# Two dense mixtures of experts replaced by routed ones, in a kernel unrolled from four streams

## The edit

Both mixtures become routed. The attention mixture still projects all 8 queries of a token, stores them in DRAM and gathers the two chosen ones back by row; scores, softmax and contexts are made for two heads instead of eight. Contexts, and later the normalised tokens, are scattered into DRAM, sorted by expert (a region per expert, slots counted by a product with a triangular matrix). A set of 4 groups is then worked off in tiles of 128 rows, 28 tiles for the heads' output and 36 for the experts: each tile loads its rows and its expert's weights, and writes its result to DRAM, from where each token gathers its two rows. The feed-forward products are plain float32. All gathers and scatters are indirect transfers issued by GpSimd, of 108 or 128 rows each: 30 for a group and 26 of padding for a set. Everything is unrolled from four streams (tokens, attention, mixture, experts), in one order for all engines that a small model with written-in costs and lags for TensorE's pieces fixes.

The diff, cut to its core:

```diff
+TILE = 128
+REGION = 2048
+SETS = [4, 4, 4, 4]
+FIRST = [sum(SETS[:s]) for s in range(len(SETS))]
+SET_OF = [s for s, n in enumerate(SETS) for _ in range(n)]
+NSET = len(SETS)
...
+def pairs_of(s, experts):
+
+    return -(-((2 * SETS[s] * GT + experts * (TILE - 1)) // TILE) // 2)
+
+
+APAIRS = [pairs_of(s, EA) for s in range(NSET)]
+FPAIRS = [pairs_of(s, EF) for s in range(NSET)]
...
+A_PIECES = [(1.4, 0), (1.4, 0), (1.4, 0), (1.4, 0), (1.4, 2), (2.4, 1.5), (1.4, 0), (1.4, 0), (1.4, 0), (2.4, 1.5),
+            (1.4, 0), (1.4, 0), (1.4, 0), (2.4, 1.5), (1.4, 1), (2.4, 1.5), (1.0, 2), (2.6, 1.5), (0, 4)]
...
+def z_pieces(s):
+
+    return ([(0, 12)] + [p for _ in range(APAIRS[s]) for p in ((0.3, 1.5), (0.9, 1.5))]
+            + [p for _ in range(SETS[s]) for p in ((0, 5), (0, 5), (0.7, 3), (1.2, 2), (0.6, 5))]
+            + [(0, 15)] + [p for _ in range(FPAIRS[s]) for p in ((0.5, 1.5), (0.9, 1.5), (0.9, 1))]
+            + [p for _ in range(SETS[s]) for p in ((0, 4), (0, 4))])
...
+    clock, order = 0.0, []
+    while True:
+        open_ = [(r, stream) for stream in "ZMAT" if at[stream] < len(pieces[stream])
+                 for r in [ready(stream)] if r is not None]
+        if not open_:
+            break
+        now = [stream for r, stream in open_ if r <= clock]
+        stream = now[0] if now else min(open_)[1]
+        start = max(clock, ready(stream))
+        n, i, cost, _ = pieces[stream][at[stream]]
+        if cost:
+            clock = start + cost
+        ended[stream] = when[stream, n, i] = start + cost
+        at[stream] += 1
+        order.append(stream)
+    return "".join(order)
...
+def weave(tokens, attention, mixture, experts):
+
+    streams = {"T": (None for g in range(G) for _ in tokens(g)),
+               "A": (None for g in range(G) for _ in attention(g)),
+               "M": (None for g in range(G) for _ in mixture(g)),
+               "Z": (None for s in range(NSET) for _ in experts(s))}
+    for name in ORDER:
+        next(streams[name])
+    for name in streams:
+        assert next(streams[name], "end") == "end", name
...
+                def load_tokens(j):
+                    for i in (2 * j, 2 * j + 1):
+                        n, k = TF[s] + i, i % 4
+                        if i % 4 == 0:
+                            _, values = nc.values_load_multi_w_load_instructions(
+                                f_tile_row[0:1, i:i + 4], engines=[mybir.EngineType.SP], min_val=0, max_val=EF * REGION)
+                            rows.update({i + m: v for m, v in enumerate(values)})
+                        if j >= 2:
+                            sp.wait_ge(xT_ps.sem, n - 3)
+                        sp.dma_start(x_tile[:, k, :], x2_dram[s].ap()[bass.ds(rows[i], TILE), :]).then_inc(x_tile_in[k].sem, 16)
+                        if j >= 2:
+                            sp.wait_ge(yf_dve.sem, n - 3)
+                        sp.dma_start(w_tile[:, k, :], A["ff_w"][bass.ds((rows[i] >> 11) * 128, 128), :]).then_inc(w_tile_in[k].sem, 16)
...
-                            mm(p_gate[:, 0:GT], sel[:, e, :], g2Tb[:, :], start=True, stop=True).then_inc(gate_ps.sem, 1)
...
-                            for c in range(DC):
-                                mm(p_up[:, 0:GT], w1_hi[:, e, c, :], xn2_hi[:, c, :], start=(c == 0), stop=False)
-                                mm(p_up[:, 0:GT], w1_lo[:, e, c, :], xn2_hi[:, c, :], start=False, stop=False)
-                                last = mm(p_up[:, 0:GT], w1_hi[:, e, c, :], xn2_lo[:, c, :],
-                                          start=False, stop=(c == DC - 1))
...
-                            for m in range(DC):
-                                cols = slice(m * 128, (m + 1) * 128)
-                                mm(p_acc[m][:, 0:GT], w2_hi[:, e % 2, cols], hid_hi[:, e % 2, :],
-                                   start=(e == 0), stop=False)
-                                mm(p_acc[m][:, 0:GT], w2_lo[:, e % 2, cols], hid_hi[:, e % 2, :], start=False, stop=False)
-                                last = mm(p_acc[m][:, 0:GT], w2_hi[:, e % 2, cols], hid_lo[:, e % 2, :],
-                                          start=False, stop=False)
...
-                        for i in range(2):
-                            last = mm(pa[n % 4][0:PT, i * KW:(i + 1) * KW],
-                                      qeT[:, b, (2 * j + i) * PT:(2 * j + i + 1) * PT], krel[:, b, :],
-                                      start=True, stop=True)
-                        last.then_inc(sr_ps.sem, 1)
...
-                        mm(pa[2 + i][:, 0:4 * T], v2[:, b, :], p2T[:, 4 * i * T:4 * (i + 1) * T],
-                           start=True, stop=True).then_inc(ctx_ps.sem, 1)
...
-                    for e in range(EA):
-                        mm(dst, ctxT[:, e, t * TT:(t + 1) * TT], moa_ow[:, e, :], start=(e == 0), stop=False)
-                    last = mm(dst, gates1T[:, t * TT:(t + 1) * TT], moa_ob[:, :], start=False, stop=True)
...
+                    for c in range(DC):
+                        last = mm(mb[(n + 1) % 2][0:TT, :], xn1T[:, c, t * TT:(t + 1) * TT], moa_qw[:, c, h * HALF:(h + 1) * HALF],
+                                  start=(c == 0), stop=(c == DC - 1))
+                    last.then_inc(q_ps.sem, 1)
+                    yield
...
+                    for k in range(2):
+                        last = mm(mb[b % 2][0:T, k * KW:(k + 1) * KW], qT[:, k, b * T:(b + 1) * T], krel[:, b, :],
+                                  start=True, stop=True)
+                    last.then_inc(sr_ps.sem, 1)
+                    yield
...
+                for j in range(APAIRS[s]):
+                    for i in (2 * j, 2 * j + 1):
+                        n, k = TA[s] + i, i % 4
+                        bank_free(i, "context")
+                        pe.wait_ge(c_in[k].sem, 16 * (sum(len(range(k, 2 * a, 4)) for a in APAIRS[:s]) + i // 4 + 1))
+                        if i >= 2:
+                            pe.wait_ge(ya_dve.sem, n - 1)
+                        turned(zb[i % 2][:, 0:TILE], c_tile[:, k, :], ident[:, :]).then_inc(cT_ps.sem, 1)
+                    yield
+                    for i in (2 * j, 2 * j + 1):
+                        n, k = TA[s] + i, i % 4
+                        pe.wait_ge(cT_act.sem, n + 1)
+                        pe.wait_ge(o_in[k].sem, 16 * (sum(len(range(k, 2 * a, 4)) for a in APAIRS[:s]) + i // 4 + 1))
+                        mm(zb[i % 2][:, TILE:TILE + D], cT_tile[:, i % 2, :], o_tile[:, k, 0:D],
+                           start=True, stop=True).then_inc(ya_ps.sem, 1)
+                    yield
...
+                for j in range(FPAIRS[s]):
+                    for i in (2 * j, 2 * j + 1):
+                        n, k = TF[s] + i, i % 4
+                        bank_free(i, "tokens")
+                        pe.wait_ge(x_tile_in[k].sem, 16 * (sum(len(range(k, 2 * f, 4)) for f in FPAIRS[:s]) + i // 4 + 1))
+                        if i >= 2:
+                            pe.wait_ge(yf_dve.sem, n - 1)
+                        for c in range(DC):
+                            last = turned(zb[i % 2][:, c * TILE:(c + 1) * TILE], x_tile[:, k, c * 128:(c + 1) * 128], ident[:, :])
+                        last.then_inc(xT_ps.sem, 1)
+                    yield
+                    for i in (2 * j, 2 * j + 1):
+                        n, k = TF[s] + i, i % 4
+                        pe.wait_ge(xT_act.sem, n + 1)
+                        pe.wait_ge(w_tile_in[k].sem, 16 * (sum(len(range(k, 2 * f, 4)) for f in FPAIRS[:s]) + i // 4 + 1))
+                        for c in range(DC):
+                            last = mm(zb[i % 2][:, 2 * TILE:3 * TILE], w_tile[:, k, c * FH:(c + 1) * FH], xT_tile[:, i % 2, c, :],
+                                      start=(c == 0), stop=(c == DC - 1))
+                        last.then_inc(up_ps.sem, 1)
+                    yield
+                    for i in (2 * j, 2 * j + 1):
+                        n, k = TF[s] + i, i % 4
+                        pe.wait_ge(hid_act.sem, n + 1)
+                        mm(zb[i % 2][:, 0:D], hid[:, i % 2, :], w_tile[:, k, DC * FH:DC * FH + D],
+                           start=True, stop=True).then_inc(yf_ps.sem, 1)
+                    yield
...
+                for t in range(NT):
+                    for k in range(2):
+                        P.indirect_dma_start(
+                            out=qg[:, t, k, :], out_offset=None, in_=q_dram[g % 2].ap(),
+                            in_offset=bass.IndirectOffsetOnAxis(ap=q_rows[:, 2 * t + k:2 * t + k + 1], axis=0)
+                        ).then_inc(qg_in.sem, 16)
...
+                        pool.wait_ge(backa_dve.sem, s + 1)
+                        pool.wait_ge(ya_dve.sem, TA[s + 1])
+                        for k in range(4):
+                            pool.wait_ge(ya_out[k].sem, 16 * sum(len(range(k, 2 * a, 4)) for a in APAIRS[:s + 1]))
+                    pool.wait_ge(x2_dve.sem, g)
+                    for t in range(NT):
```

(197 more changed lines are left out.)

2089 lines of the change are left out of this document (1120 added, 969 removed).

## What the kernel has to compute

```python
def _topk_gates(logits, k):
    top_vals, top_idx = jax.lax.top_k(logits, k)
    g = jax.nn.softmax(top_vals, axis=-1)
    onehot = jax.nn.one_hot(top_idx, logits.shape[-1], dtype=logits.dtype)
    return jnp.einsum('...k,...ke->...e', g, onehot)
...
    gates = _topk_gates(x @ gate_w, KA)                                     # KA = 2 of EA = 8
    q = (jnp.einsum('bsd,edh->bseh', x, q_w) + q_b) * HD ** (-0.5)          # HD = 128
    k = x @ k_w + k_b
    v = x @ v_w + v_b
    scores = jnp.einsum('bqeh,bkh->beqk', q, k)
    rel_s = jnp.einsum('bqeh,rh->beqr', q, rel_table)
    rel_idx = jnp.clip(pos[None, :] - pos[:, None], -MAXP, MAXP) + MAXP
    scores = scores + jnp.take_along_axis(rel_s, rel_idx[None, None], axis=-1)
    p = jax.nn.softmax(scores, axis=-1)
    ctx = jnp.einsum('beqk,bkh->bqeh', p, v)
    out = jnp.einsum('bqeh,ehd,bqe->bqd', ctx, o_w, gates)
    return out + jnp.einsum('bqe,ed->bqd', gates, o_b)
...
    gates = _topk_gates(x @ gate_w, KF)                                     # KF = 2 of EF = 16
    h = jax.nn.relu(jnp.einsum('bsd,edh->bseh', x, w1) + b1)                # FH = 128
    out = jnp.einsum('bseh,ehd,bse->bsd', h, w2, gates)
    return out + jnp.einsum('bse,ed->bsd', gates, b2)
...
h = jnp.concatenate([_L0_tok_ref(x), txt], axis=1)
h = h + _L0_attn_ref(_layernorm(h))
h = h + _L0_ffn_ref(_layernorm(h))      # x = src + moa(norm(src)); x + moe_ffn(norm(x))
```

## Where the time went without the edit

| what | value |
|---|---|
| time, median of 3 runs | 2213.46 us (2210.15 to 2222.11) |
| profiled execution: time, span | 2225.74 us, 2223.9 us |
| PE busy | 2115.5 us, 95% of the span |
| DVE, ACT, POOL busy | 1136.8, 945.6, 579.8 us (51, 43, 26%) |
| the six groups of expert products (L494 to L496, L505, L507, L508) | 1044.9 us together |
| all 38 PE groups, each by its own busy time | 2747.2 us together |
| DMA | 69.24 MB, mean 31 GB/s |
| granted TensorE clock, mean | 0.944 |

### Profiler output for the unedited kernel

The page is one execution under the profiler, slowest core; times in us unless marked ns, Lnnn a source line. Parts: engine busy times, 40 slices in busy tenths (PEclk is TensorE's granted clock), DMA queues, the critical chain, the costliest instruction groups (busy, mean ns, idle before and its releaser), DMA issues.

```text
span 2223.9 us, 37959 instructions
## 1 busy us (share of the span) xinstructions
PE 2115.5 (95%) x13376; PEld 1769.0 (80%) x13376; DVE 1136.8 (51%) x2993; ACT 945.6 (43%) x2225; POOL 579.8 (26%) x598
## 2 busy tenths in 40 slices
PE   6889999999999999999999999999999999999988
PEld 5769788787877878788787877878788787887866
DVE  3355554644546355553644656355553654546453
ACT  2234534434444344534444444444534445344433
POOL 2022231421323223231331323123231322313222
PEclk8788999989999899999999999899999999999998
DMA  3220201002020020200102020020200102010010
GB/s 124 80 52 1 57 10 43 24 1 60 7 57 10 1 60 7 57 10 22 45 1 59 8 57 10 1 60 7 57 10 16 51 1 57 10 42 11 1 49 10
DMA packets 115368, 69.24 MB, mean 31 GB/s; under 512 B 66269, under 2 KB 110438, under 8 KB 114834
## 3 DMA queue, kind: packets, MB, share of 16 engines
q1 hardware_dynamic: 113298, 61.58, 10.5%
q10 hardware_dynamic: 1920, 5.31, 0.7%
HBM read 34.69 MB, written 32.18 MB: 30 GB/s over the span
## 4 chain that ended last, share of the span: by engine, by line
PE 68%; issue 15%; DVE 8%; POOL 4%; DMA 2%; ACT 1%; SPq 1%; DVEq 0%; POOLq 0%; ACTq 0%
PE pa L718 6%; PE pa L551 6%; PE pa L574 5%; PE pa L643 5%; PE pa L659 5%; PE p_up L494 4%; PE pa L563 3%; PE pa L457 3%; PE p_acc L505 2%; PE p_up L496 2%; PE p_up L495 2%; PE p_acc L508 2%; PE p_acc L507 2%; PE pa L605 2%; PE pa L469 2%
## 5 line engine op out<-in xcount | busy, mean ns | idle before, releaser
L830 ACT ACTIVATE hid_hi<-gated 128x324 fp32r<-128x324 f32 x256 | 121.0, 473 | 438.4 <-PE p_acc L508 380.2
L1033 POOL TENSOR_TENSOR w_lo<-ff_w,w_hi 128x256 fp32r<-128x256 f32 x256 | 194.3, 761 | 375.8 <-ACT w_hi L835 375.6
L1215 DVE SCALAR_TENSOR_TENSOR gated<-p_up,ff_b,gate 128x324 f32<-128x324 f32 x256 | 141.3, 552 | 226.0 <-PE p_up L496 222.7
L1047 POOL TENSOR_TENSOR scores_room<-scores_room,s2max 108x486 f32<-108x486 f32 x128 | 128.0, 1000 | 307.7 <-DVE s2max L1272 307.7
L494 PE MATMUL p_up<-xn_hi,w_hi 128*128 128x324 f32 x512 | 195.2, 381 | 8.9 <-DVE gated L1215 8.8
L551 PE MATMUL pa<-qeT,sr 128*108 128x81 f32 x1536 | 180.4, 277 | 17.1 <-issue 14.5
L551 PEld LDWEIGHTS pa<-qeT,sr 128*108 128x108 f32 x1536 | 171.0, 192 | 25.7 <-issue 22.5
L505 PE MATMUL p_acc<-hid_hi,w_hi 128*128 128x324 f32 x512 | 189.2, 370 | 2.3 <-POOL w_lo L1033 0.5
L1068 POOL TENSOR_TENSOR sr<-sr,scores_room 108x486 f32<-108x486 f32 x48 | 63.9, 1331 | 448.6 <-DMA scores_room<-rel_scratch 448.6
L718 PE MATMUL pa<-moa_ow,ctxT 128*108 128x256 f32 x768 | 175.2, 381 | 0.5 <-ACT ctxT L936 0.5
L496 PE MATMUL p_up<-xn_lo,w_hi 128*128 128x324 f32 x512 | 166.4, 325 | 0.0
(11 more groups left out here) (171 smaller groups left out, 4301.0 us busy)
## 6 DMA issues: line engine op xcount, KB each, us to landing
rel_scratch<-sr SPq DMA_DIRECT2D x64, 407.5 KB
xT<-x_in SPq DMA_DIRECT2D x16, 588.0 KB, 3.8
scores_room<-rel_scratch SPq DMA_DIRECT2D x128, 51.3 KB
out<-src ACTq DMA_DIRECT2D x16, 324.0 KB
scores_room<-rel_scratch SPq DMA_DIRECT2D x128, 34.2 KB
scores_room<-rel_scratch SPq DMA_DIRECT2D x128, 17.1 KB
hT<-txt_in SPq DMA_DIRECT2D x32, 64.0 KB, 2.0
gated<-ff_w_in SPq DMA_DIRECT2D x16, 128.0 KB, 2.2
```

The lines of the kernel that those rows point to most:

```text
L1033: nc.gpsimd.tensor_tensor(w2_lo[:, e % 2, :], ff_w2[:, e, :], w2_hi[:, e % 2, :].bitcast(F32), ALU.subtract).then_inc(w2lo_pool.sem, 1)
```

## Forecast, written ahead of the run

The prediction took TensorE to bound the kernel throughout. 1200 us of remaining busy time, 260 us more for the tail and 240 us of stalls elsewhere summed to 1700 us, within 1490 to 2000 us.

## Timing with the edit

Slower: a run takes 19.0% more time than it did.

The changed kernel takes 2635.64 us (median of 4 runs, 2633.62 to 2645.24), against 2216.41 us before: a ratio of 1.190, with a 95% interval of 1.186 to 1.195. TensorE does much less, and its clock and its busy share both fall.

A forecast was written before the change was run, and what follows sets the result against it.

The forecast's parts named there:

- The step that failed: Whole kernel: TensorE, busy 2115.5 of 2223.9 us, bounds it, so work taken from it shortens the time.
- The terms of TensorE's sum: TensorE's work: about 1200 us less by groups, about 920 us of busy time, so some 1200 us stay.
- The tail: Last set's experts behind the last group: 300 to 350 us against some 70 us of TensorE work, 260 us more.
- The stalls in the body: Stalls outside the tail, from four streams in one fixed order and longer chains through DRAM: 240 us.
- The rival: GpSimd's queue and DRAM: 584 indirect transfers and about 270 MB stall every stream, near 2350 us; chance of slower 0.11.

## Review

### Why the prediction was wrong

**The main cause.** The dense experts, which the change takes away, had cost almost nothing, and the routed ones that replace them are expensive in time. With 13 of the 16 dense experts left out the old kernel took 2182.85 us for 2234.57 beside it, so all 16 cost some 64 us, good to a few tens. The changed kernel takes 2635.64 us, and 1516.73 without its experts stream (the routing of tokens and the tiles of both mixtures): that stream costs 1119 us, though TensorE is busy for only 383 us more with it. The rest of the change gains: three streams that take 1517 us stand against some 2170 us (2234.57 less 64) of the old kernel without feed-forward experts, which still holds the mixture's output. The balance, 1119 less 64 and 653, is the loss: some 400 us, 419 by the medians.

**The step that failed: that TensorE bounds the kernel throughout, so that work taken from it shortens the time until another engine or a chain of latencies takes over.** It was read from a busy share of 95%. But in the old kernel the experts' products were put where TensorE would have waited. With 13 of the 16 experts left out a round, the work on one group of four sequences, took 133 us instead of 134 (between starts of the keys' product). The groups of the experts' products and gates, each by its own busy time, lost 910 us together, TensorE's busy time 227 us and the kernel 52 us. The experts had filled waits, which the run without them shows open: TensorE was idle for 64 of 500 us instead of 14. And they had held up the clock: in the same 500 us the granted clock was 0.96 with them and 0.82 with 3 of 16, and the product of probabilities and values in the attention mixture took 786 ns instead of 466 over the run. So the time of a round was set by its other steps, TensorE's own slowed products among them; how much of it is waits and how much the clock was not separated. The Trainium skill says in "TensorE: Matmul & The Clock Gate", Part 1, that a recently idle array runs at half clock and activity releases it. The trace agrees, with a granted clock of 0.60 behind the last group of the changed kernel, where TensorE is busy for 199 of 565 us.

**The terms of TensorE's sum.** It said that 1200 us of busy time stay; 1646 us were measured. It took the time of groups out of busy time in the ratio of their sums, 2747 to 2115.5. By that ratio the 910 us would have been 701 us of busy time, and they were 227. It also carried prices from a granted clock of 0.944 over to a kernel that waits and ran at 0.732: an expert's tile was priced at 1.24 us and took 1.88 (65.5 + 104.1 + 101.2 us over 144 tiles). By the two mean clocks 1646 us would be some 1276 us at the old clock, a rough scaling.

**The tail.** It was to be 300 to 350 us for the last set of four groups; 565 us were measured from the last group's end. The last set alone takes 405 us, the rest of the set before it 160. The tiles were priced well: 36 of the experts in 108 us (122 by the prediction's price) and 28 of the attention mixture in 62 (59). The rest was not: the routing of one group's tokens is 33.0 us of steps in a row, four times in a set; filling the experts' last slots with zeros is 17 more transfers of 1.3 us; and the four final gathers are 12.4 us each.

**The stalls in the body.** They were to be 240 us. TensorE is idle for 621 us of the first 2068 (2068 - 1447). The sets are one series: they begin at 466, 1138, 1734 and 2228 us and take 672, 596, 494 and 405 us, and each of the first three ends before the next begins. The second to fourth did not wait for their groups: the contexts of these had been issued to DRAM by 1003, 1550 and 2070 us, 135 us or more before. Four times the 405 us that a set takes alone, behind the first 466, is 2086 us, more than the forecast of 1700 without any stall. The prediction put only the last set into series and hid the others behind TensorE's work. That a shorter chain shortens the kernel was shown: with 288 gathers as plain loads and nearly the same busy time of TensorE the kernel took 2402.87 us, 233 us less, and the sets 54, 32, 56 and 64 us less.

**The rival.** If GpSimd's transfers and the traffic through DRAM held the queues, the time was to be near 2350 us. The direction came out, beyond its size. That the traffic is the limit is not borne out: 276 MB pass, and the DMA engines are busy for 44% in the tail and 68% at most in slices of 66 us. The transfers do cost, 1.3 us each in GpSimd's queue, but not chiefly by holding up attention: moving its subtractions out of that queue gave 22 us, and making 288 of the 584 transfers plain loads gave 233. Of these 233 us, 64 lie in the last set, where only the experts' chain runs, and 26 ahead of the first set. What the rest owes to the experts' chain and what to the attention mixture's own gathers was not separated.

**The order of the streams.** The lags written into it are too short (22.5 us for a round of routing of 33.0), which looked like the cause. But the two other orders that were tried are no faster: with the measured lags the kernel took 2689.29 us, with halved ones 2680.62. A later place lets the other streams go ahead (their end moved from 2069 to 1919 us) and delays the experts. An earlier one does the opposite (2271 us): there the second to fourth set began 76 us or more behind the last gather of the set before, but within 7 us behind the last store of their groups' contexts, so the experts waited for the other streams. A fixed order over in-order engines decides who waits, and these three ended within 2.1% of each other; that no order is faster is not shown.

**Open.** What part of the gain from some 2170 to 1517 us is the routed attention mixture and what the weaving was not separated. Nor was tried what a set takes beside the other streams at full clock, or what the old kernel takes without its dense experts at the clock that it had with them.

### What to carry to other kernels

A high busy share of the engine with filler work does not show that it is the bound: take most of the filler out and time the kernel, before you replace it with something that saves work. Price work that goes through DRAM (gather, statistics, route, scatter, pad, load) as a chain in time, by latencies, and multiply by how often it runs in series; price matmuls at the clock of a kernel that waits. When two orders of the same work shift the waits and leave the sum, shorten the chain itself.

### What the hardware showed beyond that

- GpSimd issues one indirect transfer every 1.3 us (1.0 busy, 0.3 between), whether 108 rows of 512 B or of 1 KB. In the tail the first data of six gathers are used 9.4 us after the first issue. The Trainium skill gives in "DMA: Bandwidth & Descriptors", "Anatomy of one DMA", a fixed cost of about 2.0 us for a transfer from GpSimd. The landing 2.8 us behind the last of six is of that size and somewhat longer; the five issues ahead of it, 6.5 us, are the larger part here.
- One and the same product (L1000) takes from 377 to 792 ns in the changed kernel, whose granted clock lies between 0.93 and 0.50 in slices of 66 us; 0.50 is the lower of the two levels, 1.2 GHz.
- With all 16 dense experts the old kernel ran 28% more matmuls in 500 us than with 3 (3071 for 2390) in 11% more busy time, at a granted clock of 0.96 for 0.82. Not all products that stay took longer with 3: over the run the product of probabilities and values in the attention mixture went from 466 to 786 ns, and the product of queries and keys stayed at 369.
